# Edge stage of a graph-attention kernel: weighing factors in PSUM, and a later place for the fades on ScalarE

**Profile.** One profiled execution on the slowest core, in us unless ns is written; L12 is line 12 of the kernel. 1 busy time (PEld: TensorE's weight loads), 2 busy tenths in 40 slices (PEclk: granted clock), 3 DMA queues, 4 the chain that ended last, 5 costly groups with the idle time before them and its releaser, 6 DMA issues. The chain is left out here.

```text
span 1285.5 us, 18090 instructions
## 1 busy us (share of the span) xinstructions
PE 1007.8 (78%) x4932; PEld 818.5 (64%) x4933; DVE 754.8 (59%) x1974; ACT 550.5 (43%) x1338; POOL 698.1 (54%) x621
## 2 busy tenths in 40 slices
PE   4847777877777778777751999998738999999973
PEld 3625665655665565656531677777717999999863
DVE  7455777777786877777868845653791111111127
ACT  1476655565655565656200433332113433334313
POOL 4177777777777777777505822020325545545205
PEclk9966687877887786878775999999558999999987
DMA  5654545454444545454219100000186666666363
GB/s 168 211 187 140 165 138 163 140 164 140 142 160 138 166 138 166 138 162 142 79 54 307 48 0 0 20 4 17 62 285 197 207 208 200 204 211 196 124 207 101
DMA packets 94133, 183.16 MB, mean 142 GB/s; under 512 B 13083, under 2 KB 56426, under 8 KB 90730
## 3 DMA queue, kind: packets, MB, share of 16 engines
q1 hardware_dynamic: 66426, 105.70, 25.7%
q0 software_dynamic: 26624, 75.80, 20.5%
q10 hardware_dynamic: 1008, 0.79, 0.2%
HBM read 160.35 MB, written 21.89 MB: 142 GB/s over the span
## 5 line engine op out<-in xcount | busy, mean ns | idle before, releaser
L554 POOL DMA_INDIRECT arena<-xs_t,src_at x416 | 443.6, 1066 | 152.9 <-issue 119.7
L794 PE MATMUL bank<-arena 128*128 128x273 f32 x832 | 298.3, 511 | 8.6 <-issue 4.3
L794 PEld LDWEIGHTS bank<-arena 128*128 128x128 f32 x832 | 196.1, 250 | 62.2 <-issue 11.9
L593 DVE TENSOR_TENSOR arena<-arena,bank 128x273 f32 x416 | 181.3, 436 | 62.7 <-PE bank L794 39.2
L707 ACT ACTIVATE arena<-lane,neglocal 128x128 f32<-128x128 f32 x416 | 131.7, 387 | 100.5 <-PE bank L794 100.5
L781 PE MATMUL bank<-dtab,arena 128*128 x832 | 126.9, 294 | 53.5 <-ACT arena L721 53.5
L781 PEld LDWEIGHTS bank<-dtab,arena 128*128 128x128 f32 x832 | 126.7, 227 | 60.6 <-issue 56.6
L1569 DVE COPY arena<-bank 128x256 f32<-128x256 f32 x64 | 27.1, 424 | 217.7 <-DVEq L75 217.7
L1684 PE MATMUL bank<-arena 128*128 128x128 f32 x1024 | 126.1, 277 | 0.0
L1434 POOL DMA_INDIRECT y_t<-arena,row_out x64 | 63.1, 986 | 112.0 <-POOLq L75 102.2
L678 DVE TENSOR_TENSOR arena<-arena 128x1024 f32<-128x1024 f32 x104 | 120.6, 1222 | 0.9
(11 more groups left out here) (286 smaller groups left out, 1267.9 us busy)
## 6 DMA issues: line engine op xcount, KB each, us to landing
arena<-in_ew SPq DMA_DIRECT2D x80, 512.0 KB, 9.0
arena<-slots_t SPq DMA_DIRECT2D x26, 1024.0 KB, 4.8
arena<-xs_t,src_at POOLq DMA_INDIRECT x416
arena<-y_t SPq DMA_DIRECT2D x6, 640.0 KB, 9.5
xs_t<-arena SPq DMA_DIRECT2D x5, 680.0 KB, 3.6
arena<-xs_t SPq DMA_DIRECT2D x5, 680.0 KB, 6.7
arena<-in_x SPq DMA_DIRECT2D x5, 640.0 KB, 7.6
xln_t<-arena SPq DMA_DIRECT2D x5, 640.0 KB, 5.2
```

The costliest lines, as they stand in the source:

```text
L554: g.indirect_dma_start(out=xg[:, n % RING, s, 0:ROW], out_offset=None, in_=scratch["xs"], in_offset=bass.IndirectOffsetOnAxis(ap=src_at[:, ...
L593: v.tensor_tensor(sums, sums, banks[2 + j % SUM_BANKS][:, 0:SUMS].unsqueeze(1), ALU.add).then_inc(s_add, 1)
L794: pe.matmul(banks[2 + j % SUM_BANKS][:, 0:SUMS], hot[:, n % HOTS, s, :], xg[:, n % RING, s, :], start=True, stop=True).then_inc(s_sum, 1)
```

**Starting point.**

| | us |
|---|---|
| median of 3 runs | 1289.41 (1288.11 to 1290.88) |
| the profiled execution, its own time | 1287.44 |
| span of its profile | 1285.5 |
| VectorE busy | 754.8 (59%) |
| GpSimd busy | 698.1 (54%) |
| ScalarE busy | 550.5 (43%) |
| TensorE matmul busy | 1007.8 (78%) |

**Computes.**

```python
alpha = jnp.sum(xs_j * a_s, axis=-1) + jnp.sum(xd_i * a_d, axis=-1)
alpha = jnp.where(alpha >= 0, alpha, 0.2 * alpha)
m = jax.ops.segment_max(alpha, dst, num_segments=n)
a = jnp.exp(alpha - m[dst])
denom = jax.ops.segment_sum(a, dst, num_segments=n)
a = a / denom[dst]
a = a * ew[:, None]
msg = xs_j * a[:, :, None]                  # 8 heads of 32 channels
out = jax.ops.segment_sum(msg, dst, num_segments=n)
```

**Patch.**

`scaled`, the 128x128 factors (exponential times edge weight) that L674 writes and the four multiplies of L678 read, moves from SBUF to the last quarter of PSUM bank 0. In ScalarE's program of a lot, `fades(n)` moves from behind the second group of one-hots to just ahead of the exponentials, behind all of that lot's turned one-hots and the third group of one-hots.

```diff
-        scaled = at(o, LOT, H); o += LOT * H
+        scaled = banks[0][:, 3 * P:4 * P].rearrange("p (s h) -> p s h", h=H)
...
                     if later:
                         onehots(n + 2, 1)
-                    if n:
-                        fades(n)
                     if more:
                         turned(n + 1, 2)
                     if later:
                         onehots(n + 2, 2)
                     if more:
                         turned(n + 1, 3)
+                    if n:
+                        fades(n)
                     exponentials(n)
```

**Effect.** Faster: a run takes 3.1% less time than it did.

The kernel takes 1249.18 us (median; 1246.27 to 1249.79) against 1288.76 us before, measured beside it: 39.6 us less, a ratio of 0.9685 with a 95% interval of 0.9671 to 0.9698. The profiled execution took 1249.79 us, its span is 1248.0 us.

The account below looks back on a forecast made before the run. It took GpSimd's gathers to pace the edge stage, VectorE almost level. The gains overlap, so the sum is GpSimd's: about 45 us, plus some 2 us in the last lot, less residue, giving 1245 us, range 1237 to 1269.

Parts of the forecast that it names:

- GpSimd is the slightly slower of the two engines: Edge stage: GpSimd's 416 gathers, 443.6 us plus about 0.30 us issue each, run slightly slower than VectorE's lot.
- a moved fade alone brings about 8 us: ScalarE's fades in the edge stage: moving them alone would bring little, since GpSimd paces; about 8 us, 1281 us.
- the case in which PSUM does not free GpSimd: Edge-stage gathers stay held up despite the PSUM factor; only about 8 us won, 1281 us.
- GpSimd's freed 20.0 us: GpSimd's edge-stage lot with one factor in PSUM: 16 x 1.25 = 20.0 us, which VectorE would follow.
- long gathers are GpSimd held up by a multiply that reads SBUF twice; one factor in PSUM frees it: Gathers begun inside weighing multiplies take 1.97 us, undisturbed 0.95; a PSUM factor should free most of 48 us.
- the moved fades take VectorE's 2.4 us per lot away: VectorE's edge-stage wait for ScalarE's exponentials, 21.3 / 9 = 2.4 us per lot, should mostly go.
- 45 us from GpSimd and 2 us in the last lot: The sum: about 45 us off through GpSimd's gathers, plus some 2 us in the last lot, less some residue.
- The excess of 48 us over 0.95 us per gather: GpSimd's gathers in the edge stage: 443.6 - 416 x 0.95 = 48 us, most of it to be freed.
- PSUM doubling the multiplies: Slower case: VectorE's 4.63 us of multiplies per lot double, 2.2 us in 26 lots, about 1345 us; slower 0.03.

**Why the prediction was right, and where its sum was off.**

**The main cause.** In the edge stage GpSimd's gathers and VectorE's lot ran at nearly the same pace, and the change shortened both. With the PSUM factors alone the gathers fell from 1066 to 964 ns each, but the kernel won only 13.9 us (1275.58 us), since VectorE's lot stayed at 21.3 us. With the moved fades alone VectorE's wait for the exponentials fell from 60.5 to 10.5 us in the whole stage, but the kernel won only 11.1 us (1278.36 us), since GpSimd's gathers were still held up, at 1040 ns each, and VectorE waited for them and for TensorE's sums instead. Together they won 39.6 us, 14.6 us more than the sum of the halves. That the pace lay where this says was shown by leaving 22 of the 416 gathers out: with the moved fades alone it took 29.0 us away, with the PSUM factors alone none (2.3 us more). TensorE gave nothing to the gain: VectorE's waits for its sums grew from 39.2 to 49.1 us.

**The prediction: GpSimd is the slightly slower of the two engines, and a moved fade alone brings about 8 us.** Right in the order of the two, and the size right by luck. The prediction gave about 8 us, 1281 us, for the case in which PSUM does not free GpSimd, without a working; the kernel with the moved fades alone took 1278.36 us. But there GpSimd still set the pace, and its 416 gathers took 432.7 us instead of 443.6, 10.9 us less: the 11.1 us are GpSimd's, which met the multiplies at other moments, and the prediction had no such term. What it did not give either is the time of the other half alone: VectorE was slower than GpSimd's freed 20.0 us as well, by 1.3 us per lot, and without the moved fades most of the gain would have been lost.

**The prediction: long gathers are GpSimd held up by a multiply that reads SBUF twice; one factor in PSUM frees it.** Right. Gathers that begin inside the multiplies took up to 1.99 us with the factors in SBUF in the kernel before, up to 1.97 with the moved fades alone, and 0.94 to 0.96 us with the factors in PSUM. The row of such a gather shows before it only the 0.30 us of issue, as with every other gather: it is held while it runs, so the engines here do not wait for one another at semaphores only. The multiplies themselves did not change (1222 and 1217 ns), and the megabyte load was issued inside them in 22 of 26 lots before, after and with either half of the change alone, so it is not the cause. Another rival is that the move shifts the tiles behind `scaled` in SBUF; no run put the factors elsewhere in SBUF, but the traces speak against it. All 60 gathers over 0.97 us in the kernel before began inside a VectorE instruction with two SBUF operands, 49 of them in the multiplies. After the change 29 are left, all inside other such instructions, six of them in L674, which still reads SBUF twice. The gathers that began inside an instruction with a PSUM operand, 170 before and 240 after, took at most 0.96 us. The Trainium skill, "SBUF — State Buffer", section "Who interferes with whom", says that a VectorE instruction with two SBUF inputs contends with a GpSimd instruction that reads SBUF, and one with at most one SBUF input, outside its 2-port performance modes, does not. The traces agree, at 1.99 and 0.95 us; that it is the gather's reading of its indices that is held is not shown by any run here.

**The prediction: the moved fades take VectorE's 2.4 us per lot away.** Right in size: 0.21 us per lot is left after the change. ScalarE makes its one-hots in the time in which it had stood at the fade. Of VectorE's lot only 1.57 us went (21.76 to 20.19 us), since it waits longer for TensorE's sums and, with GpSimd still the slightly slower engine, 13.2 us in all for gathers.

**The prediction: 45 us from GpSimd and 2 us in the last lot, 1245 us.** The measured 1249.18 lies in the range, 4 us above. Both terms of the sum were too large. The excess of 48 us over 0.95 us per gather held something that the weighing multiplies do not cause. One gather of lot 0 takes 5.36 us, before any of them: it began 0.27 us behind the start of L569, a comparison of two SBUF operands, and ended 0.12 us behind the end of L570, which works on SBUF alone. Both stay, and this gather takes 5.48 us after the change. The rows before:

```profile
74.42 3.59 DVE L569 TENSOR_TENSOR arena<-arena 128x3302 f32<-128x3302 f32 x1
78.05 1.88 DVE L570 TENSOR_SCALAR arena<-arena 128x3302 f32<-128x3302 f32 x1
```

```profile
74.69 5.36 POOL L554 DMA_INDIRECT arena<-xs_t,src_at  x1 [0.30 <-issue]
```

The gathers became 443.6 - 400.5 = 43.1 us shorter. Of these, 41.8 us reached the issue of the last gather (632.7 to 590.9 us), and 38.9 us the last weighing (651.3 to 612.4 us). The 2.9 us between are, as the profiled execution has it, a late arrival: VectorE waited 4.0 us for the rows of lot 23, and its lots behind it, at 19.8 us each, are too near GpSimd's 20.0 to catch up. GpSimd was not late there: it issued that lot's last gather at 550.74 us, 7.8 us before. The megabyte load, issued 0.8 us ahead of that gather, took 8.2 us to land, where the one before it took 4.9; that it delayed the gather's rows is likely, but no run shows it. The row of the wait (VectorE's timeline of the changed kernel):

```profile
558.51 0.44 DVE L607 TENSOR_TENSOR arena<-arena,bank 128x256 f32<-128x256 f32 x1 [4.00 <-DMA arena<-xs_t,src_at]
```

The 2 us expected in the last lot did not exist: with no one-hots left to make, ScalarE was on time there already. In the kernel before, that lot's factors waited 0.21 us:

```profile
651.28 0.38 DVE L674 TENSOR_TENSOR arena<-arena,weight 128x128 f32<-128x128 f32 x1 [0.21 <-ACT arena L726]
```

**The prediction's way to a slower kernel, PSUM doubling the multiplies.** It did not come: the four take 4.62 us, before 4.63. (Its sum, 2.2 us in 26 lots, gives 57 us and so about 1347 us rather than 1345.)

**What to carry to other kernels.**

Where two engines run level in a stage, read both paces (first to last start of a line that comes once per lot) before pricing a change: shortening the slower one is worth only the distance to the other, 14 us here, and shortening the other brought 11 us only because the slower one's hold-up changed with it, while both together were worth 40. A wait that an in-order engine makes early for something needed late holds up all that stands behind it; move the wait down to its user. When GpSimd issues gathers one after the other, look for gathers that are longer beside long VectorE operations with two SBUF operands; putting one operand in PSUM was free here.

**What the runs showed of the hardware.**

The hold-up depends on when a gather begins. In the kernel before, the one that began at 308.48 us, inside the first multiply but 0.1 us before its end at about 307.44 + 4.63 / 4 = 308.60, took 1.00 us; the next, at 309.79, just behind the start of the third multiply, took 1.97, about one multiply of 1.16 us more, less a little.

```profile
308.48 1.00 POOL L554 DMA_INDIRECT arena<-xs_t,src_at  x1 [0.30 <-issue]
```

The whole trace bears this out: 49 gathers began 0.05 to 1.04 us behind the start of a multiply, and each ended 2.03 to 2.05 us behind it, the early ones after 1.99 us, the late ones after 1.00. The four that began within 0.04 us of the start took 0.94 to 0.95, and so did those that had begun 0.4 to 0.7 us before the first multiply. So only a gather's beginning is held by these multiplies, and only until the running one is about to end; the page's mean of 1066 ns hides it. After the change the 69 gathers that began at such moments took 0.94 to 0.96 us. For the same reason the total excess changed with the phase alone: with the moved fades alone, and the same multiplies, the gathers took 432.7 us instead of 443.6, and the kernel was 11.1 us faster.
